# Attention scores from two float32r parts, products two pairs behind the scores, inserts behind the products

### What does this kernel compute?

```python
v = _log_map_approx(mu, x)
q = (v @ Wq.T).reshape(B, T, h, dh).transpose(0, 2, 1, 3)
k = (v @ Wk.T).reshape(B, T, h, dh).transpose(0, 2, 1, 3)
vv = (v @ Wv.T).reshape(B, T, h, dh).transpose(0, 2, 1, 3)
...
sc = jnp.einsum('bhqd,bhkd->bhqk', q * gh, k) / jnp.sqrt(jnp.asarray(dh, x.dtype))
at = jax.nn.softmax(sc, axis=-1)
out = jnp.einsum('bhqk,bhkd->bhqd', at, vv).transpose(0, 2, 1, 3).reshape(B, T, d)
```

### What was edited?

Keys and queries are split into two float32r parts instead of three bf16 parts. The contraction still has 4 rows per head dimension (two parts, a one, a zero), and the passes over the query's parts are two. Making the parts takes one rounding and one subtraction; the subtraction reads the keys straight from the PSUM bank, and the bank is free for the next scores when the subtraction has ended (before: when a copy to SBUF had ended). Elements of both operands have 4 bytes. The probability buffers are six, the product of a pair comes two pairs later than its scores, and the insert stands behind the product.

```diff
-PARTS = 3
-KS = PARTS + 1
+PARTS = 2
+ONE = PARTS
+KS = 4
...
-PROBS = 4
+PROBS = 6
+LAG = 2
...
-        K_op = sb("K_op", [P, NB, NG, BT], BF16)
-        Q_op = sb("Q_op", [P, NG, PARTS, QT], BF16)
+        K_op = sb("K_op", [P, NB, NG, BT], F32R)
+        Q_op = sb("Q_op", [P, NG, PARTS, QT], F32R)
...
             sp.wait_ge(S["q_hi"], 1)
-            sp.wait_ge(S["q_mid"], 1)
             sp.wait_ge(S["q_low"], 1)
             load_q(0)
-            sp.wait_ge(S["k_mid"], 1)
+            sp.wait_ge(S["k_low"], 1)
             load_part(0, 1)
-            sp.wait_ge(S["k_low"], 1)
-            load_part(0, 2)
             sp.wait_ge(S["shift_ready"], 1)
-            sp.dma_start(Q_op[PARTS:P:RT, :, 0, :], shift_bf).then_inc(S["shift_in"], 16)
+            sp.dma_start(plain(Q_op[ONE:P:RT, :, 0, :]), plain(shift_one)).then_inc(S["shift_in"], 16)
...
                     if what == KEYS:
-                        pe.wait_ge(S["k_kept"], 2 * (of - 1) + half + 1)
+                        pe.wait_ge(S["k_low"], before(of) + half + 1)
...
-                for pair in range(STEPS // 2 + 1):
+                for pair in range(STEPS // 2 + LAG):
                     if pair < STEPS // 2:
                         score(p, pair)
-                        if p == 0:
-                            insert(pair)
-                    if pair == STEPS // 2:
+                    if pair == STEPS // 2 + LAG - 1:
                         place(p, 0)
-                    if pair:
-                        product(p, pair - 1)
+                    if pair >= LAG:
+                        product(p, pair - LAG)
+                    if pair < STEPS // 2 and p == 0:
+                        insert(pair)
...
-                hi, mid, low = (k_parts[:, b, i, of] for i in range(PARTS))
+                hi, low = (k_parts[:, b, i, of] for i in range(PARTS))
                 dve.wait_ge(S["k_ps"], n)
-                dve.tensor_copy(k_f[:, of], bank_of(KEYS, b, half)).then_inc(S["k_kept"], 1)
-                dve.wait_ge(S["k_kept"], n - 1)
-                dve.tensor_copy(hi, k_f[:, of]).then_inc(S["k_hi"], 1)
-                dve.wait_ge(S["k_low"], n - 1)
-                k_left(n, k_f[:, of], hi, rk[:, of])
-                dve.wait_ge(S["k_left"], n)
-                dve.tensor_copy(mid, rk[:, of]).then_inc(S["k_mid"], 1)
-                k_low(n, rk[:, of], mid, low)
+                dve.tensor_copy(hi, bank_of(KEYS, b, half)).then_inc(S["k_hi"], 1)
+                k_low(n, bank_of(KEYS, b, half), hi, low)
```

More of the change, by code:

```diff
@@ L14 @@
 from concourse import mybir
-F32, BF16, I32 = mybir.dt.float32, mybir.dt.bfloat16, mybir.dt.int32
+F32, F32R, BF16, I32 = mybir.dt.float32, mybir.dt.float32r, mybir.dt.bfloat16, mybir.dt.int32
 ALU = mybir.AluOpType
@@ L146, in build @@
         g_fm = sb("g_fm", [P, QT])
-        qg, rq, rq2 = (sb(n, [P, QT]) for n in ("qg", "rq", "rq2"))
-        q_parts = sb("q_parts", [P, PARTS, QT], BF16)
+        qg = sb("qg", [P, QT])
+        q_parts = sb("q_parts", [P, PARTS, QT], F32R)
         sqq = sb("sqq", [P, QT], BF16)
-        rk, k_f = sb("rk", [P, BT]), sb("k_f", [P, BT])
-        k_parts = sb("k_parts", [P, NB, KS, BT], BF16)
+        k_parts = sb("k_parts", [P, NB, KS, BT], F32R)
         sqk = sb("sqk", [P, BT], BF16)
         shift_f = sb("shift_f", [P, QT])[0:H, :]
-        shift_bf = sb("shift_bf", [P, QT], BF16)[0:H, :]
-        shift_parts = sb("shift_parts", [P, PARTS, QT], BF16)[0:H, :, :]
+        shift_one = sb("shift_one", [P, QT], F32R)[0:H, :]
+        shift_none = sb("shift_none", [P, QT], F32R)[0:H, :]
+        shift_parts = sb("shift_parts", [P, PARTS, QT], F32R)[0:H, :, :]
         kmax = sb("kmax", [P, 2])
@@ L206, in build @@
         m2_ps m2_sb g_ready clipped sq_act ln_in ln_out v_ready vT_ps vT_dve vT_act q_ps k_ps v_ps v_done
-        q_hi q_left q_mid q_low qg_ready q_sq k_hi k_left k_mid k_low k_sq nk_ps kmax_ready nq_ps z_ready z_ln
-        bound shift_ready rest_ps gates_sb k_kept cb1_ready ffn_ready
+        q_hi q_low qg_ready q_sq k_hi k_low k_sq nk_ps kmax_ready nq_ps z_ready z_ln
+        bound shift_ready rest_ps gates_sb cb1_ready ffn_ready
         scores exped pv_done o_evac norm wo_ps h2_done h2T_ps h2T_done gate_ps up_ps gate_th
         gated glu_done down_ps y_ready y_stored tail epow_in epow_out flag_in flag_ps flag_ready warm
-        num_placed den_placed shift_loaded max_scores max_taken max_T shift_in parts_ones unshifted""".split()
+        num_placed den_placed shift_loaded max_scores max_taken max_T shift_in parts_set first_ones none_ready unshifted""".split()
         S = {n: sem(n) for n in names}
@@ L222, in flat, with plain @@
             return a.rearrange("p a b -> p (a b)")
+        def plain(a):
+            return a.bitcast(F32)
         def row_gate():
@@ L250, in load_part @@
             def load_part(g, n):
-                sp.dma_start(K_op[n:P:KS, 0, g, :], k_parts[rows_of(g), 0, n, :]).then_inc(K_loaded[0][g], 16)
+                sp.dma_start(plain(K_op[n:P:KS, 0, g, :]), plain(k_parts[rows_of(g), 0, n, :])).then_inc(K_loaded[0][g], 16)
             def load_k(b, g, of, loaded):
-                sp.dma_start(K_op[:, b, g, of], k_parts[rows_of(g), b, :, of]).then_inc(loaded, 16)
+                sp.dma_start(plain(K_op[:, b, g, of]), plain(k_parts[rows_of(g), b, :, of])).then_inc(loaded, 16)
             def load_q(g):
                 for r in range(PARTS):
-                    sp.dma_start(Q_op[r:P:KS, g, :, :], q_parts[rows_of(g), :, :]).then_inc(Q_loaded[g], 16)
-            sp.wait_ge(S["ones_bf_ready"], 1)
-            sp.dma_start(K_op[PARTS:P:KS, 0, 0, :], ones_bf[0:RT, :]).then_inc(K_loaded[0][0], 16)
+                    sp.dma_start(plain(Q_op[r:P:KS, g, :, :]), plain(q_parts[rows_of(g), :, :])).then_inc(Q_loaded[g], 16)
+            sp.wait_ge(S["first_ones"], 2)
+            load_part(0, ONE)
+            load_part(0, ONE + 1)
             sp.wait_ge(S["Q_zero"], 1)
@@ L268, in _ @@
             sp.wait_ge(S["q_hi"], 1)
-            sp.wait_ge(S["q_mid"], 1)
             sp.wait_ge(S["q_low"], 1)
             load_q(0)
-            sp.wait_ge(S["k_mid"], 1)
+            sp.wait_ge(S["k_low"], 1)
             load_part(0, 1)
-            sp.wait_ge(S["k_low"], 1)
-            load_part(0, 2)
             sp.wait_ge(S["shift_ready"], 1)
-            sp.dma_start(Q_op[PARTS:P:RT, :, 0, :], shift_bf).then_inc(S["shift_in"], 16)
-            sp.wait_ge(S["parts_ones"], 1)
+            sp.dma_start(plain(Q_op[ONE:P:RT, :, 0, :]), plain(shift_one)).then_inc(S["shift_in"], 16)
+            sp.wait_ge(S["parts_set"], 2)
             for g in range(1, NG):
@@ L286, in _ @@
                     sp.wait_ge(S["k_hi"], before(b) + half + 1)
-                    sp.wait_ge(S["k_mid"], before(b) + half + 1)
                     sp.wait_ge(S["k_low"], before(b) + half + 1)
@@ L299, in _ @@
             with sp.If(sp.value_load(flag_i[0:1, 0:1], min_val=0, max_val=1)):
-                sp.wait_ge(S["zero_ready"], 1)
-                sp.dma_start(Q_op[PARTS:P:RT, :, 0, :], zero_bf[0:H, :])\
+                sp.wait_ge(S["none_ready"], 1)
+                sp.dma_start(plain(Q_op[ONE:P:RT, :, 0, :]), plain(shift_none))\
                     .then_inc(S["unshifted"], 16)
@@ L304, in _ @@
                 for a in range(PARTS):
-                    sp.dma_start(Q_op[PARTS:P:RT, :, a, :], shift_parts[:, a, :])\
+                    sp.dma_start(plain(Q_op[ONE:P:RT, :, a, :]), plain(shift_parts[:, a, :]))\
                         .then_inc(S["shift_loaded"], 16)
@@ L314, in _ @@
             pool.memset(mhalf[:, :], -0.5).then_inc(S["const_ready"], 1)
-            pool.memset(k_parts[:, :, PARTS, :], 1.0).then_inc(S["parts_ones"], 1)
+            pool.memset(plain(k_parts[:, 0, ONE, :]), 1.0).then_inc(S["first_ones"], 1)
+            pool.memset(plain(k_parts[:, 0, ONE + 1, :]), 0.0).then_inc(S["first_ones"], 1)
             pool.memset(V_op[:, :, :], 1.0).then_inc(S["ones_ready"], 1)
@@ L330, in _ @@
             pool.tensor_copy(hs_bf[:, 0:H], hs_sb).then_inc(S["hs_ready"], 1)
+            pool.memset(plain(k_parts[:, 1:NB, ONE, :]), 1.0).then_inc(S["parts_set"], 1)
+            pool.memset(plain(k_parts[:, 1:NB, ONE + 1, :]), 0.0).then_inc(S["parts_set"], 1)
+            pool.memset(plain(shift_none), 0.0).then_inc(S["none_ready"], 1)
             roots(0)
@@ L386, in _ @@
             act.wait_ge(S["k_hi"], 1)
-            act.activation(sqk[:, :], k_parts[:, 0, 0, :], ACT.Square).then_inc(S["k_sq"], 1)
-            act.wait_ge(S["k_left"], 1)
-            act.activation(k_parts[:, 0, 1, :], rk[:, :], ACT.Identity).then_inc(S["k_mid"], 1)
+            act.activation(sqk[:, :], plain(k_parts[:, 0, 0, :]), ACT.Square).then_inc(S["k_sq"], 1)
             act.wait_ge(S["z_ready"], 1)
@@ L497, in score @@
                 if p == 0 and pair == 0:
-                    pe.wait_ge(S["q_left"], 1)
+                    pe.wait_ge(S["qg_ready"], 1)
```

(15 more changed lines are left out.)

### What did one profiled run look like?

How to read it: one execution, slowest core, us unless ns; L and a number is a source line. 1 busy time by engine, 2 the same in 40 slices (tenths; PEclk the granted TensorE clock), 3 DMA queues, 4 the chain that set the end, 5 groups by cost and what they waited for, 6 DMA issues and landing times.

```text
span 122.2 us, 3636 instructions; the slowest of 8 cores (116.5 to 122.2 us)
## 1 busy us (share of the span) xinstructions
PE 106.1 (87%) x1506; PEld 57.0 (47%) x1508; DVE 70.0 (57%) x290; ACT 74.9 (61%) x94; POOL 21.7 (18%) x22
## 2 busy tenths in 40 slices
PE   5799989894999999999999899999998986859940
PEld 1144636432445555544556444556545444315740
DVE  6287678998267785347776332473912017985630
ACT  4012644614778878898878798878899994003200
POOL 8940470004322003500003500000000000040000
PEclk9999999999599999999999999999999999998699
DMA  4338700113555014200022300025100000000010
GB/s 65 65 92 219 274 0 0 46 40 65 126 127 155 3 38 102 46 3 5 0 48 60 69 5 0 5 43 109 25 5 0 5 0 0 5 0 3 0 32 19
DMA packets 7142, 5.82 MB, mean 48 GB/s; under 512 B 1092, under 2 KB 6484, under 8 KB 7124
## 3 DMA queue, kind: packets, MB, share of 16 engines
q1 hardware_dynamic: 6836, 5.43, 18.6%
q10 hardware_dynamic: 288, 0.14, 0.6%
HBM read 2.73 MB, written 0.13 MB: 23 GB/s over the span
## 4 chain that ended last, share of the span: by engine, by line
PE 49%; ACT 15%; DVE 12%; DMA 7%; SPq 6%; issue 3%; POOL 3%; DVEq 0%
PE ps L524 18%; ACT probs L402 14%; PE ps L540 14%; PE ps L626 4%; DMA cols<-columns_dram 4%; SPq L256 3%; PE ps L421 3%; PE ps L557 3%; SPq L261 2%; PE ps L462 2%; PE ps L456 2%; DMA K_op<-k_parts 2%; DMA Q_op<-shift_bf 1%; POOL pair_root L321 1%; DVE junk L928 1%
## 5 line engine op out<-in xcount | busy, mean ns | idle before, releaser
L402 ACT ACTIVATE probs<-ps 128x1024 f32<-128x1024 f32 x64 | 62.2, 1021 | 13.9 <-PE ps L524 12.9
L540 PE MATMUL ps<-probs,V_op 128*32 128x256 f32 x512 | 35.1, 393 | 0.5 <-ACT probs L402 0.5
L524 PE MATMUL ps<-Q_op,K_op 32*128 32x256 bf16 x768 | 27.4, 274 | 4.0 <-ACT probs L402 2.9
L524 PEld LDWEIGHTS ps<-Q_op,K_op 32*128 32x128 bf16 x768 | 17.8, 94 | 18.8 <-issue 15.0
L421 PE MATMUL ps<-ones_bf 128*128 128x512 bf16 x72 | 20.5, 429 | 3.1 <-DVE ones_bf L663 1.5
L540 PEld LDWEIGHTS ps<-probs,V_op 128*32 128x32 f32 x512 | 13.5, 110 | 13.7 <-issue 4.7
L421 PEld LDWEIGHTS ps<-ones_bf 128*128 128x128 bf16 x74 | 7.6, 108 | 13.0 <-issue 3.8
L321 POOL TENSOR_TENSOR small<-small,half 128x4 f32<-128x4 f32 x4 | 4.0, 1008 | 38.8 <-DVE small L710 38.8
L341 POOL TENSOR_TENSOR tail_small<-tail_small,half 128x2 f32<-128x2 f32 x1 | 0.8, 801 | 37.1 <-DVE tail_small L956 37.1
L321 POOL TENSOR_TENSOR pair_root<-pair_in,half 128x8 f32<-128x8 f32 x4 | 6.5, 1636 | 4.7 <-DVE pair_in L725 4.7
L777 DVE COPY V_op<-ps 128x256 f32<-128x256 f32 (+1 forms) x7 | 3.2, 461 | 4.9 <-PE ps L462 4.9
(11 more groups left out here) (147 smaller groups left out, 110.4 us busy)
## 6 DMA issues: line engine op xcount, KB each, us to landing
K_op<-k_parts SPq DMA_DIRECT2D x24, 64.0 KB, 2.2
x_tm<-x_dram SPq DMA_DIRECT2D x4, 256.0 KB, 5.2
Q_op<-q_parts SPq DMA_DIRECT2D x12, 48.0 KB, 2.0
K_op<-k_parts SPq DMA_DIRECT2D x3, 128.0 KB, 2.6
wmod_sb<-wmod_dram SPq DMA_DIRECT2D x1, 256.0 KB, 5.7
w_att_sb<-w_att_dram SPq DMA_DIRECT2D x1, 192.0 KB, 5.0
wg_f<-wgt_dram SPq DMA_DIRECT2D x1, 192.0 KB, 3.3
wu_f<-wut_dram SPq DMA_DIRECT2D x1, 192.0 KB, 3.3
```

The lines of the kernel that those rows point to most:

```text
L402: act.activation(probs[:, j % PROBS, :], score_slot(j), ACT.Exp).then_inc(S["exped"], 1)
L524: ins = pe.matmul(score_slot(2 * pair + i // 2)[:, i % 2, QT * k:QT * (k + 1)], K_op[rows, b, g, P * (t + k):P * (t + k + 1)], Q_op[rows, ...
L540: ins = pe.matmul(sums(g)[32 * i:32 * (i + 1), :], V_op[:, kt, VW * h:VW * h + 32], probs[:, (2 * pair + i // 2) % PROBS, at:at + QT], sta ...
```

### How long did it take before?

| what | before |
|---|---|
| time, median of 3 runs | 122.14 us (119.93 to 524.4) |
| the profiled execution's own time (slowest core, span) | 122.2 us |
| spans of the 8 cores in that execution | 116.5 to 122.2 us |
| first score to last product | 28.2 to 102.2 us |
| TensorE (PE) matmul busy | 106.1 us, 87% |
| ScalarE (ACT) busy, of it the 64 exponentials | 74.9 us, 62.2 us |
| VectorE (DVE) busy | 70.0 us |
| ScalarE idle ahead of exponentials, mostly waiting for scores | 13.9 us |

### What did the forecast say?

The attention loop sets the time: ScalarE in 14 pairs without an insert, TensorE in 18 with one. 122.1 - 4.7 (scores) - 1.3 (start) + 12.6 (waits) = 128.7 us; predicted 128.5, range 124.5 to 134, slower by over 2% at 0.80.

### Faster or slower?

Slower: a run takes 12.0% more time than it did.

The changed kernel takes 135.18 us (median of 4 runs, 134.88 to 135.27) beside 121.66 us for the kernel before: 1.120 times as long (95% interval 1.106 to 1.134). The profiled execution has a span of 133.1 us on its slowest core and 131.0 to 133.1 us over the eight (before: 116.5 to 122.2).

The account below looks back on a forecast made before the run.

Parts of the forecast that it names:

- the saving by fewer score instructions: Pairs with an insert: a float32r pass costs what a bf16 pass does, scores 0.77 to 0.51 us, 4.7 us less.
- the wait behind inserts: Next scores wait for VectorE's emptying: 0.6 us behind transposes, 1.0 keys, 0.5 values, 6 times each, 12.6 us more.
- The half-rate pass: Score passes: float32r streams at half the bf16 rate, scores take 1.0 us and the time goes to about 138 us.
- The start: Before the loop: the shift, ready at 24.93 us but sent at 26.33, goes out behind fewer parts, 1.3 us less.
- ScalarE sets the pace: 14 pairs without an insert: two exponentials of about 1.02 us set the time; fewer score passes bring nothing.
- Sending the product two pairs behind its scores: Loop: the lag of two doesn't hide the wait, as TensorE runs in order; the sum has no term for it.
- The strongest case for the other side: Inserts: half the wait overlaps TensorE's gaps, float32r gains its full third, the saved 6 us win narrowly: 119.5 to 122 us.

### Why was the prediction wrong?

The main cause of the outcome, 121.66 to 135.18 us: the insert was moved behind the product, so that the next scores follow it directly and must wait until VectorE has emptied the PSUM bank that both use. (An insert is the small piece of TensorE work that makes keys and values of the next block.) TensorE idled 0.61 us behind each value insert and 1.07 us behind each key insert, where the product of 1.00 us used to run. The move alone, made in the kernel before, gave 134.5 us (1.105 times); taken back in the changed kernel, it gave 122.2 us.

The prediction named this cause and the direction, and said 128.5 us with 134 as its upper end; the time fell outside. Its sum had 6.6 us more; the mean span of the eight cores grew by 13.0. Two terms of the sum were mis-sized most: the saving by fewer score instructions (put at 4.7 us, measured 1.8) and the wait behind inserts (put at 12.6 us, measured 15.2). Point by point:

- **The exposed wait behind inserts, put at 12.6 us: right in kind, too small.** It had 0.6, 1.0 and 0.5 us behind transposes, keys and values. Measured from the end of the insert to the next scores it is about 0.72, 1.13 and 0.69 us, six times each: 15.2 us. Counted is from where TensorE would have begun its next matmul (0.64 us after the start of a key or value insert, 0.37 us for transposes, the spacing that the kernel before had) to the next scores. The copy of 0.43 us was right; the steps around it were priced too low. On the slowest core a value insert starts at 72.08 us, the next matmul could start at 72.72, the insert's last result is out at 72.79 (0.71 us after its start), the copy runs from 72.83 to 73.27, and the scores start at 73.41. Behind transposes ScalarE's exponential and VectorE's copy ended at nearly the same time, so the 0.72 us there is not VectorE's alone.
- **A score pass was taken to cost what a bf16 pass costs, so 0.77 us would become 0.51: this step failed.** The 16 float32r instructions of a pair take 0.67 us until the product starts (from 70.41 to 71.08 us on the slowest core), 42 ns each, where the 24 bf16 ones took 0.77, 32 ns each. A third fewer instructions gave 0.10 us a pair, 1.8 us in the 18 pairs and not 4.7. The half-rate pass, which was named as the far side (1.0 us a pair), wasn't there either.
- **The start, 1.3 us less because the shift is sent earlier: this step failed too.** The first scores came at 27.28 us, for 27.37. The shift did leave 1.08 us earlier relative to when it was made, but TensorE wasn't waiting for it all that time. Ahead of the first scores it runs 17 matmuls of its own (15 that only keep it busy, two that clear the sums), and in the kernel before it then idled only 0.54 us for the shift. In the changed kernel that idle time is gone and the first scores follow these matmuls at once: 3.76 us from the first of them, for 4.37. So 0.6 us was all that an earlier shift could bring. It was hidden, as all of this began 0.53 us later in this execution; with the order alone changed, whose start is the old one, it began 0.48 us later as well, so that part is spread between executions.
- **"ScalarE sets the pace" in pairs without an insert, so shorter scores bring nothing there: wrong, to the kernel's good.** These pairs went from 2.05 to 1.96 us, 0.9 us in ten. The old pace was a loop: scores 0.86 us in the chain, then an exponential of 1.03, whose end releases the next scores. With the steps between them that is 2.05 us, a little over ScalarE's own two exponentials of 1.94. Shorter scores brought the loop below them, and now ScalarE sets the pace: in these pairs the chain of waits of the changed kernel runs almost only through its exponentials, back to back, 1.94 us for two.
- **Sending the product two pairs behind its scores was taken to cost nothing.** It left TensorE with little to do in the first pairs, its granted clock fell to 0.50 in six of eight cores, and the first stretch with inserts took 19.12 us where the others took 18.4. With float32r parts and the insert ahead of the product, the kernel with a lag of two and six buffers is at 1.010 of the kernel before, and the one with a lag of one and four buffers at 0.985. That the idle start brought the clock down is argued: two cores with the lag kept 1.00, and three cores of the kernel before, without it, fell. That the lag doesn't hide the wait behind an insert was right: it changes only which product runs ahead of the insert, and none stands behind it.
- **The strongest case for the other side,** that half of the waits would fall into gaps TensorE has anyway, didn't come about: in pairs with inserts TensorE had next to no gaps (0.17 us in six pairs together). The case's own numbers didn't lead to its 119.5 to 122 us either: half of 12.6 is 6.3, more than the 6.0 saved, so 122.1 - 6.0 + 6.3 is 122.4 us and no gain. Float32r does win by itself: with its parts alone the kernel took 120.27 us, 0.985 times.

In sum: 2.9 us from the score passes, 2.6 us from the waits, 1.2 us from the start and 0.7 us from the clock were missed on one side, 0.9 us from the pairs without inserts and 0.5 us of earlier gaps on the other, with 0.2 us in the tail: 6.2 of the 6.4 us that the mean span grew beyond the forecast.

On the slower float32r instruction, the rows show this much: its weight load of the same 32x128 tile takes 191 ns where the bf16 one took 94. The Trainium skill, "TensorE: Matmul & The Clock Gate", section "Weight-path perf modes — Fast Weight Load (FWL) and DoubleRow", says that loads of 128 weight columns run in a fast mode only for types other than FP32. The doubled load agrees with that rule if float32r counts as FP32 there. No run here took the load apart from the matmul, so that it is the load that holds the pace at 42 ns stays argued.

On the main cause, TensorE did not fetch the later product to fill the wait: behind a key insert it idled 1.07 us although the probabilities of the next product were made before the insert began, and it ran that product only behind the scores. The same page, section "The mechanism", says that matmuls start and end strictly in program order; the trace agrees in every pair with an insert.

### What carries over to other kernels?

When producer and consumer of a PSUM bank stand on two engines, look at what the in-order engine does between its write and the next write to that bank; work of about the length of the other engine's reading belongs exactly there. Moving it away exposes the wait in every round, even when no engine gets busier. A bundle of changes should be timed in its parts: here the data type gained 1.5% by itself and the reordering shipped with it lost 10.5%.

Price a new data type from nothing but a row of the same instruction form, or put both rates in the range. And when a stage's pace is a little longer than its busiest engine's work, look for a loop between two engines; shortening either side of it pays until that engine's own work is reached.

### What did the runs show of the hardware?

- Float32r matmuls of 32x128 weights and 256 columns, four row tiles in turn: 16 in 0.67 us (42 ns each), bf16 24 in 0.77 us (32 ns each); their weight loads 191 and 94 ns.
- From the end of an insert's last matmul to VectorE's start about 0.04 us, from VectorE's end to the next matmul about 0.14 us. With the 0.07 us by which a matmul's end lies behind the earliest start of the next one, a copy of 0.43 us holds TensorE up for about 0.69 us.
- Twice the bytes in the key loads (128 KB for 64 KB) raised the median time to landing only from 2.2 to 2.7 us, and no scores of the insert stretches of the changed kernel waited for them. At the loop's start a load took 4.31 us to land on one core, pair 2's scores waited for their keys on four of the eight cores, and on one of these they came 0.5 us late.
